# A conv-attention and FFN layer on eight cores: another order for the last chunks of the first stage, part of the skip moved out of group 0, one float32 unit fewer

## The edit

In the first stage the calls on TensorE, ScalarE, VectorE and GpSimd behind the early steps' start are in another order. VectorE sets up the scales between the maxima of chunks 5 and 6 and not ahead of those of chunk 4. Group 0's skip (four Relu tiles, high and low part) is made among the last early exponentials and not in units 10 to 15 of group 0; GpSimd's input scales for it come earlier. Unit 12 of group 0 is no longer a float32 unit (unit 6 of group 0 lies in the early half, so it never was one here).

```diff
-FULL = (6, 12, 14)
-POOL_LOW = tuple(i for i in range(NU) if i not in FULL)
+FULL = ((14,), (6, 12, 14), (6, 12, 14), (6, 12, 14))
+FULL_UNITS = {(g, i) for g in range(NG) for i in FULL[g]}
...
-SKIP_RELU_AT, SKIP_HIGH_AT = ((10, 11, 12, 13), (1, 4, 7, 10)), (14, 12)
-LOW_SKIP_AT = (15, 13)
+SKIP_RELU_AT, SKIP_HIGH_AT, LOW_SKIP_AT = (1, 4, 7, 10), 12, 13
...
 # TensorE
                 turn_stacks(5)
+                qkv_products(7)
                 early_values(4)
-                qkv_products(7)
+                first_maxima(4, 2, 2)
                 early_values(5)
-                first_maxima(4, 2, 2)
+                first_maxima(5, 0, 2)
                 early_values(6)
-                first_maxima(5, 0, 2)
+                first_maxima(5, 2, 2)
                 early_values(7)
                 turn_stacks(6)
                 early_values(8)
-                set_up_scales()
-                first_maxima(5, 2, 2)
-                turn_stacks(7)
                 first_maxima(6, 0, 2)
                 early_values(9)
+                turn_stacks(7)
+                set_up_scales()
                 first_maxima(6, 2, 2)
                 early_values(10)
                 first_maxima(7, 0, 2)
                 early_values(11)
+                early_values(12)
                 first_maxima(7, 2, 2)
-                early_values(12)
...
 # ScalarE
             early_exponentials(1)
+            early_exponentials(2)
             scale_qkv(5)
-            early_exponentials(2)
...
             early_exponentials(5)
+            scale_qkv(6)
             early_exponentials(6)
-            scale_qkv(6)
+            scale_qkv(7)
             early_exponentials(7)
-            scale_qkv(7)
+            stack_k(6)
             early_exponentials(8)
-            stack_k(6)
-            early_exponentials(9)
             copy_stacks(6)
             stack_k(7)
+            early_exponentials(9)
+            copy_stacks(7)
             early_exponentials(10)
-            copy_stacks(7)
-            for kt in range(11, EARLY_TILES):
-                early_exponentials(kt)
+            skip_tile(0, 0)
+            early_exponentials(11)
+            skip_tile(0, 1)
+            early_exponentials(12)
+            skip_tile(0, 2)
+            early_exponentials(13)
+            skip_tile(0, 3)
+            early_exponentials(14)
+            early_exponentials(15)
+            skip_high(0)
...
 # VectorE
             stats(7)
-            set_up_scales()
             maxima(4)
             maxima(5)
+            set_up_scales()
+            maxima(6)
             set_up_tops()
-            maxima(6)
             maxima(7)
...
 # GpSimd
             low_v(4)
+            rstd_input()
+            skip_scales()
             rstd_a(5)
...
             low_v(7)
-            rstd_input()
-            skip_scales()
+            low_skip(0)
             for n in range(UNITS):
```

More of the change, by code:

```diff
@@ L168, in low_no @@
 def low_no(gq, i):
-    return sum(unit_no(g, j) >= 0 and (g, j) <= (gq, i) for g in range(gq + 1) for j in POOL_LOW)
+    return sum(unit_no(g, j) >= 0 and (g, j) <= (gq, i) and (g, j) not in FULL_UNITS
+               for g in range(gq + 1) for j in range(NU))
 def slot_before(gq, i):
@@ L205, in value_slot @@
     return j if j < EARLY_CHUNKS else EARLY_CHUNKS + j % 2
-assert all(kt // TPC < EARLY_CHUNKS or kt // TPC >= NCH - 2 for i in FULL for kt in (KPU * i, KPU * i + 1))
+assert all(kt // TPC < EARLY_CHUNKS or kt // TPC >= NCH - 2 for g, i in FULL_UNITS for kt in (KPU * i, KPU * i + 1))
 def build(nc, A):
@@ L607, in values @@
                 s = 1 + n // HALF
-                if i in POOL_LOW:
+                if (g, i) not in FULL_UNITS:
                     pe.wait_ge(low_pool, low_no(g, i))
@@ L628, in values @@
                         first, final = n % HALF == 0 and h == 0 and t == 0, n % HALF == HALF - 1 and h == KPU - 1
-                        if i in FULL:
+                        if (g, i) in FULL_UNITS:
                             last = mm(acc, p32[:, i % RING, at:at + P], full_values(kt),
@@ L960, in exponentials @@
                 act.wait_ge(st_ready, n + 1)
-                if before and (i in POOL_LOW or before[1] in FULL):
+                if before and ((gq, i) not in FULL_UNITS or before in FULL_UNITS):
                     act.wait_ge(pv_done, unit_no(*before) + 1)
-                if i in POOL_LOW:
+                if (gq, i) not in FULL_UNITS:
                     act.activation(p_hi[:, i % RING, :].rearrange("p (h n) -> p h n", h=KPU), scores, ACT.Exp,
                                    scale=SCALE).then_inc(high_act, 1)
-                if before and before[1] in POOL_LOW:
+                if before and before not in FULL_UNITS:
                     act.wait_ge(low_pool, low_no(*before))
@@ L982, in unit @@
                     half_factor(g)
-                if i in SKIP_RELU_AT[g > 0]:
-                    skip_tile(g, SKIP_RELU_AT[g > 0].index(i))
-                if i == SKIP_HIGH_AT[g > 0]:
+                if g > 0 and i in SKIP_RELU_AT:
+                    skip_tile(g, SKIP_RELU_AT.index(i))
+                if g > 0 and i == SKIP_HIGH_AT:
                     skip_high(g)
@@ L1617, in _ @@
             low_v(7)
-            rstd_input()
-            skip_scales()
+            low_skip(0)
             for n in range(UNITS):
                 gq, i = unit_at(n)
-                if i in POOL_LOW:
+                if (gq, i) not in FULL_UNITS:
                     low_part(n)
-                if i == LOW_SKIP_AT[gq > 0]:
+                if gq > 0 and i == LOW_SKIP_AT:
                     low_skip(gq)
```

## What the kernel has to compute

```python
def attention_part(x):                      # x: (4, 384, 64, 64), already normalised over channels
    xn = layernorm(x[:, :96]) * ln_w + ln_b
    qkv = bn(einsum('oc,bchw->bohw', w_qkv, xn))        # 16 + 16 + 96 channels
    q, k, v = split(qkv)
    attn = softmax(einsum('bcn,bcm->bnm', q, k) * 16 ** -0.5)   # 4096 x 4096 for an image
    out = einsum('bcn,bmn->bcm', v, attn)
    xm = relu(concatenate([out, x[:, 96:]], axis=1))    # the other 288 channels: the skip
    return bn(einsum('oc,bchw->bohw', w_proj, xm))

x = x + attention_part(ln_c(x))
t = tokens(x)
t = t + gelu(ln_t(t) @ kron(c_fc_1, c_fc_2).T) @ kron(c_proj_1, c_proj_2).T
```

## Where the time went without the edit

| what | value |
|---|---|
| time, median of 3 runs | 277.37 us (276.59 to 277.42) |
| profiled execution: its own time | 278.45 us |
| its span, slowest core (core 7) | 276.6 us |
| spans of the eight cores | 272.2 to 276.6 us |
| mean granted clock of the cores | 0.963 to 0.994 (core 7: 0.975) |
| busy on core 7: TensorE (PE) | 237.0 us (86%) |
| VectorE (DVE) | 204.0 us (74%) |
| ScalarE (ACT) | 189.5 us (69%) |
| GpSimd (POOL) | 165.4 us (60%) |
| chain that ended last | PE 62%, DVE 11%, issue 9%, POOL 7%, ACT 6%, DMA 2% |

### Profiler output for the unedited kernel

The page is one execution under the profiler, slowest core; times in us unless marked ns, Lnnn a source line. Parts: engine busy times, 40 slices in busy tenths (PEclk is TensorE's granted clock), DMA queues, the critical chain, the costliest instruction groups (busy, mean ns, idle before and its releaser), DMA issues.

```text
span 276.6 us, 5900 instructions; the slowest of 8 cores (272.2 to 276.6 us)
## 1 busy us (share of the span) xinstructions
PE 237.0 (86%) x2230; PEld 164.6 (60%) x2230; DVE 204.0 (74%) x543; ACT 189.5 (69%) x297; POOL 165.4 (60%) x139
## 2 busy tenths in 40 slices
PE   0257878879898999999999999997999998996784
PEld 0146536767665776678776787785788544442132
DVE  0795989972888878878888778871557997999133
ACT  2039473783369888989899898959855575757560
POOL 0057453686019499997989879896575010576600
PEclk9999999986999999999999999997999999999799
DMA  2999997000000000340003300033006100011233
GB/s 72 273 273 280 286 220 114 1 1 2 0 0 2 2 0 5 51 65 2 2 2 57 59 2 0 4 60 57 2 2 98 16 2 0 4 46 68 90 124 129
DMA packets 13820, 17.13 MB, mean 62 GB/s; under 512 B 3456, under 2 KB 12928, under 8 KB 13792
## 3 DMA queue, kind: packets, MB, share of 16 engines
q1 hardware_dynamic: 11392, 13.54, 18.8%
q0 software_dynamic: 2112, 3.15, 7.0%
q10 hardware_dynamic: 288, 0.07, 0.1%
HBM read 10.46 MB, written 3.15 MB: 49 GB/s over the span
## 4 chain that ended last, share of the span: by engine, by line
PE 62%; DVE 11%; issue 9%; POOL 7%; ACT 6%; DMA 2%; ACTq 0%; DVEq 0%; POOLq 0%
PE ps L600 9%; PE ps L707 7%; PE ps L547 7%; PE ps L630 6%; PE ps L633 5%; PE ps L635 5%; PE ps L637 5%; PE ps L584 3%; PE ps L741 3%; PE ps L732 3%; DMA ident<-in_ident 2%; PE ps L757 2%; DVE mxp L1254 2%; PE ps L556 2%; ACT vq L893 2%
## 5 line engine op out<-in xcount | busy, mean ns | idle before, releaser
L1590 POOL TENSOR_TENSOR pool<-pool 128x1024 f16<-128x1024 f32 x45 | 97.6, 2195 | 32.5 <-ACT pool L968 32.2
L1249 DVE TENSOR_REDUCE mxp<-ps 128x1 f32<-128x512 f32 x96 | 64.6, 690 | 12.8 <-PE ps L547 11.0
L968 ACT ACTIVATE pool<-ps 128x1024 f32<-128x1024 f32 x56 | 57.2, 1036 | 1.5 <-PE ps L600 1.5
L964 ACT ACTIVATE pool<-ps 128x1024 f16<-128x1024 f32 x45 | 46.5, 1032 | 12.8 <-PE ps L600 12.8
L633 PE MATMUL ps<-vs,pool 128*128 128x97 f16 x360 | 52.5, 208 | 0.4 <-DVEq L1178 0.4
L635 PE MATMUL ps<-vs,pool 128*128 128x96 f16 x360 | 52.4, 209 | 0.0
L637 PE MATMUL ps<-vs,pool 128*128 128x97 f16 x360 | 52.3, 207 | 0.0
L1006 ACT ACTIVATE pool<-ps,gelu_scale 128x512 f32<-128x512 f32 x48 | 31.1, 692 | 20.1 <-PE ps L732 20.1
L635 PEld LDWEIGHTS ps<-vs,pool 128*128 128x128 f16 x360 | 35.4, 98 | 6.8 <-issue 0.3
L633 PEld LDWEIGHTS ps<-vs,pool 128*128 128x128 f16 x360 | 35.1, 98 | 5.7 <-POOL pool L1590 0.9
L600 PE MATMUL ps<-qs,ks 99*128 99x512 bf16 x112 | 33.6, 381 | 3.7 <-ACT pool L968 2.7
(11 more groups left out here) (179 smaller groups left out, 462.0 us busy)
## 6 DMA issues: line engine op xcount, KB each, us to landing
xtok<-in_xtok SPq DMA_DIRECT2D x7, 768.0 KB, 14.1
xtok<-shift_row POOLq DMA_DIRECT2D x4, 768.0 KB, 6.8
out<-xtok SPq DMA_DIRECT2D x3, 768.0 KB, 3.6
wide<-in_x SPq DMA_DIRECT2D x8, 192.0 KB, 13.2
xtok<-in_xtok SPq DMA_DIRECT2D x4, 192.0 KB, 7.0
out<-xtok SPq DMA_DIRECT2D x4, 192.0 KB, 1.9
wp_raw<-in_w_proj_t SPq DMA_DIRECT2D x1, 576.0 KB, 8.3
fc_raw<-in_fc_t SPq DMA_DIRECT2D x3, 192.0 KB, 9.3
```

What stands on the lines that cost most here:

```text
L964: act.activation(p_hi[:, i % RING, :].rearrange("p (h n) -> p h n", h=KPU), scores, ACT.Exp, scale=SCALE).then_inc(high_act, 1)
L968: act.activation(p32[:, i % RING, :].rearrange("p (h n) -> p h n", h=KPU), scores, ACT.Exp, scale=SCALE).then_inc(exp_done, 1)
L1249: v.tensor_reduce(mxp[:, t, c:c + 1], ps[:, MAX_BANKS[n % 2], :], AX.X, ALU.max).then_inc(mx_free, 1)
L1590: g.tensor_tensor(p_lo[:, i % RING, :], p32[:, i % RING, :], p_hi[:, i % RING, :], ALU.subtract).then_inc(low_pool, 1)
```

## On the chip

Change in run time: -1.3%.

The changed kernel takes 273.73 us (median; 273.57 to 273.73 in its undisturbed executions) against 277.38 us before: 3.65 us less by the medians, and a ratio of 0.9865, 95% interval 0.9823 to 0.9906. In a fourth execution several cores showed a lower clock than the rest and it took 295.55 us; ratios leave such executions out. Once more, beside the last experiments, it took 273.72 us with a ratio of 0.9864 (0.9829 to 0.9900). Beside the first four experiments the kernel before has a median of 278.16 us over 31 executions, 29 of them between 276.0 and 278.9 us.

What follows compares the result with a forecast made beforehand. The prediction took TensorE and VectorE waiting for each other to bound the first stage, and TensorE the rest; 1.0 + 2.3 + 1.2 = 4.5 us off 277.4 gave 272.9 us, range 270.2 to 276.2.

Steps and rivals of the forecast that it cites:

- the pause and half speed: First stage, 55 to 79 us: TensorE's 1.54 us pause and half speed behind it shrink or go, 1.0 and 2.3 us.
- the term for group 0: Group 0, second stage: ScalarE sheds skip work and gains one float16 exponential; of 2.2 us net, 1.2 us counted.
- the lost float32 unit: Group 0: the unit that is no longer float32 costs GpSimd 2.1 us, which its gaps hold.
- The rival: Skip work delays last early exponentials, clock falls as second stage starts: 3.3 us lost, 278.4 us; chance of slower 0.07.

Runs made afterwards that it cites:

- the last experiments: The changed kernel with only group 0's skip back in its units 10 to 15, 275.05 us; and the changed kernel itself once more, 273.72 us.
- the first four experiments: Kernel before with the new order alone 276.45 us, with only the skip moved 278.79; changed kernel with GpSimd's low part late 274.35, set-up back 279.74.

## Looking back

### Why the prediction was right

The prediction gave 272.9 us (270.2 to 276.2) where 277.38 us became 273.73, and the pause and half speed that it wanted to remove from the first stage are gone. But that term was too large, the term for group 0 had the wrong reason, and a gain that the prediction didn't have made up for both: that the total came so near is in part luck.

- Main cause: VectorE's scale set-up, 3.2 us, stood ahead of the maxima of the first stage's fifth chunk (chunk 4), and TensorE paused 1.54 us for it and then ran at half speed. With everything of the change kept and only that set-up put back, the kernel took 279.74 us against 273.73: 6.0 us more. Between the slowest cores of the two profiles, 6.3 us apart, the first stage makes 4.1 us of it and a fall of the clock near 190 us 1.5. That is more than the change itself gave, since TensorE's new order needs the maxima earlier than the old one: in that run it paused for 3.22 us. The new order of the first stage on all four engines, with nothing else changed, took 276.45 us against 278.16, 1.7 us less. Not separated was what the set-up's move gives with TensorE's old order, and what TensorE's new order gives with ScalarE's old one.
- The parts, between the slowest cores of the two profiled executions: the first stage took 2.7 us less, but the core that is slowest now reaches it 0.8 us later, so it ends 1.9 us earlier; group 0 gave 0.7, a later fall of the clock 1.6, and the stretch behind it 0.5, whose cause stays open. Of these 4.7 us the prediction had counted the first two, with 3.3 and 1.2 us.
- "Pause and half speed removed, 1.0 and 2.3 us." The place and the sign were right. On the slowest core the first stage, from the first early scores to the second stage's first exponential, fell from 32.3 to 29.6 us, 2.7 us against 3.3 predicted. The term was too large since it took core 7 for all cores. Each core of the kernel before ran at half speed either in the first early products (eight matmuls each, of group 0's weights with the values) or behind the pause. The four of the first kind came to the maxima late enough to have no pause (their waits were 0.2 us or less up to 65 us), and their first stage took 29.4 to 30.0 us. The change removes only the second; the slowest core after it is one that was slow at its start (29.6 us). A core without either needs 27.0 us, in the changed kernel and in the one with the new order alone: on a core that starts fast the stage gave 3.7 to 5.3 us (30.7 to 32.3 before), more than the term, but such a core isn't the slowest any more.
- "1.2 us from ScalarE's relief in group 0" was the wrong reason. With the skip moved and the rest as before the kernel got slower, 278.79 us against 278.16 by the medians, ratio 1.0041, and group 0's first stretch, between the copies of shift rows that open the second stage and its second segment, 0.38 us longer. What makes that stretch shorter, by 0.66 us, is unit 12's product with the values on TensorE, three float16 products in place of a float32 one: the prediction had counted the lost float32 unit as a cost for GpSimd. TensorE's timelines, before (core 3) and after (core 1); where rows are left out stand the float16 products:

```profile
91.63 0.38 PE L547 MATMUL ps<-ks,qs 96*128 96x512 bf16 x1
91.85 1.03 PE L630 MATMUL ps<-vq,pool 128*128 128x97 f32 x8
92.71 0.38 PE L547 MATMUL ps<-ks,qs 96*128 96x512 bf16 x1
92.93 1.03 PE L630 MATMUL ps<-vq,pool 128*128 128x97 f32 x8
93.89 0.39 PE L567 MATMUL ps<-ident_b,nms 128*3 128x128 bf16 x4
```

```profile
90.35 0.38 PE L547 MATMUL ps<-ks,qs 96*128 96x512 bf16 x1
...
91.11 0.39 PE L547 MATMUL ps<-ks,qs 96*128 96x512 bf16 x1
...
91.95 0.39 PE L567 MATMUL ps<-ident_b,nms 128*3 128x128 bf16 x4
```

  From the maxima tile ahead of the product to the transposes of the shift rows it took 93.89 - 91.63 = 2.26 us and takes 91.95 - 90.35 = 1.60 us, with the same two maxima tiles in it: 0.66 us, the whole of what the stretch lost. The skip's move is worth 0.37 us only beside that: with unit 12 in float16 and the skip left in group 0, the next segment took 18.15 us and not 17.78. So group 0 gave 0.66 us against the 1.2 counted, and without the skip's move it would have been 0.3.
- The late fall wasn't in the prediction at all. In the second stage's last part TensorE pauses 1.86 us in every kernel here. On core 7 of the kernel before the clock fell behind it, as its timeline and windows show:

```profile
189.29 0.82 PE L600 MATMUL ps<-qs,ks 99*128 99x512 bf16 x2 [1.86 <-ACT pool L968]
...
188.00:192.00 4.00, 2.71 (x27) 2.35 (x28) 0.00 (x0) 4.00 (x7) 2.71 (x2) 0.69 0.23 37
192.00:196.00 4.00, 4.00 (x40) 2.59 (x39) 0.39 (x1) 3.35 (x4) 3.59 (x2) 0.88 0.02 6
```

  The way from the last copy of shift rows to the first Gelu took 32.5 us there and 30.9 in the changed kernel, 1.6 us. With the new order alone the slowest core had it in the profile, and by its mean clock (0.981) in all ten executions, and the kernel stayed at 276.45 us. So about 1.6 of the 2.7 us between that kernel and the changed one are this fall, 0.66 the unit, and 0.4 stays open. The pause is no shorter in the changed kernel, and none of the ten cores that started slow in its two profiles fell behind it. The kept traces show what goes with the fall, though no run varied it alone. On each core all recorded changes of the clock lie on one even grid of time, to 0.002 us. In the eight profiles, 43 of the 64 cores ended the pause between 0.32 and 1.90 us behind a point of that grid, and none fell; the 21 others ended it earlier or later in the step, and all fell. The slow starters with the new order alone are in the second group, those of the changed kernel in the first. By this the change didn't remove the cause of the fall but moved the pause to where none follows, which is luck: nothing in the prediction aimed at it. A small shift undoes it: with GpSimd's low part of the skip alone put back into unit 15, a core that had started slow ended the pause 1.92 us behind such a point, fell, and needed 275.6 us.
- The rival, skip work that delays the early exponentials and a clock that falls as the second stage starts, didn't come: the four Relu tiles lie in ScalarE's gaps, TensorE's longest wait for an exponential there was 0.34 us on the slowest core, and on no core is a clock below 1.00 on record from 56 to 180 us.

The Trainium skill's page "TensorE: Matmul & The Clock Gate", section "What's actually happening", says that the clock is set by how busy TensorE has lately been, in windows that run on regardless of the kernel. By that rule the same pause may or may not bring a fall, by where it lies in such a window, and the traces agree as far as that: the pause of 1.86 us was followed by a fall on 3 of 8 cores before, 4 of 8 with the new order alone, none in the changed kernel's first profile and 2 of 8 in its second, and where in the step of the grid it ended told them apart.

### What to carry to other kernels

Where one engine has a long block of set-up and another waits for its results through two buffers, move the block behind as many of the results as the other can use, and check the other engine's order with it: TensorE's new order with VectorE's old place of the set-up was slower than the kernel before (279.74 us against 278.16). Whether the set-up's move alone would have done was not run. Look at every core's clock and not only at the slowest core's: a gain on the slowest core ends where the next core's own loss begins. A relieved engine is worth its busy time only where it ends last; here about 3.1 us of skip work taken out of ScalarE's group 0 alone gave nothing, and 0.66 us off TensorE came through whole once ScalarE was relieved too; without that 0.37 us of it was lost again one segment later. And when a total comes out as forecast, add up its parts: here a fall of the clock that nobody had counted stood in for what the counted terms lacked.

### What the runs showed of the hardware

- In the traces of the kernel before, of the skip's move alone and of the set-up put back, 15 of 24 cores paused near 59 us, for 1.52 us at least, and all 15 ran at half speed behind it, for 3.4 to 6.8 us. The ten pauses of 1.52 to 1.54 us all ended 2.3 to 3.0 us behind a point of the even grid on which their core's recorded clock changes lie, where the later pause of 1.86 us also brought a fall on every core, so these runs don't show that such a pause brings one wherever it lies. The other 9 had run their first early products at half speed, had no wait over 0.66 us there and did not fall. In these three kernels a core thus pays one of the two losses in this stage.
- The pause of 1.86 us at about 187 us is followed by half speed for 3.4 us on some cores and by full speed on others of the same kernel (2 against 6 in the changed kernel's second profile; 21 against 43 in all eight profiles).
- The granted clock on record can read 1.00 while products take 1.86 us where full speed takes 1.03 (core 6 of the changed kernel, 50 to 55 us). The Trainium skill's page "TensorE: Matmul & The Clock Gate", section "Seeing it yourself", warns that clock events in a trace have been unreliable; the trace agrees.
- A VectorE subtraction of two SBUF operands took 2.61 us for 0.56, from 76.71 us on, beside a GpSimd instruction that ran to 78.91 us (the skip moved, the rest as before); a VectorE product took 1.69 us for 0.56 in the changed kernel, and 0.56 with GpSimd's instruction moved away. The first group 0 stretch was no shorter for it, 17.04 us with and without. The Trainium skill's page "SBUF — State Buffer", section "Who interferes with whom", says that a VectorE instruction with two SBUF inputs contends with a GpSimd one that reads SBUF; the trace agrees.
